# Mixture-of-experts feed-forward: small powers between blocks of scatters in place of memsets between transfers

**Profiler page.** How to read it: one execution, slowest core, us unless ns; L and a number is a source line. 1 busy time by engine, 2 the same in 40 slices (tenths; PEclk the granted TensorE clock), 3 DMA queues, 4 the chain that set the end, 5 groups by cost and what they waited for, 6 DMA issues and landing times.

```text
span 1434.7 us, 23386 instructions
## 1 busy us (share of the span) xinstructions
PE 1280.3 (89%) x6904; PEld 1104.1 (77%) x6904; DVE 895.4 (62%) x2190; ACT 626.3 (44%) x1088; POOL 972.8 (68%) x1340
## 2 busy tenths in 40 slices
PE   5697999999997699999999999896888999999990
PEld 5596888888875578888888888786776878888870
DVE  5666532354649997878878787776647522354553
ACT  2143334444334456566565665553242324434420
POOL 3578882385878497887979788630785882484876
PEclk9799999999998899999999999998988999999995
DMA  9975575587763201000000100111624575687753
GB/s 357 405 278 171 185 259 197 189 273 250 251 227 128 92 2 36 25 31 16 31 16 29 44 0 30 58 55 52 272 99 172 190 241 191 215 273 232 230 176 113
DMA packets 86919, 218.43 MB, mean 152 GB/s; under 512 B 16272, under 2 KB 28560, under 8 KB 85904
## 3 DMA queue, kind: packets, MB, share of 16 engines
q1 hardware_dynamic: 62224, 149.82, 29.4%
q0 software_dynamic: 24576, 67.14, 14.7%
HBM read 109.43 MB, written 107.48 MB: 151 GB/s over the span
## 4 chain that ended last, share of the span: by engine, by line
PE 56%; DVE 19%; issue 10%; POOL 8%; DMA 4%; ACT 3%; DVEq 0%; POOLq 0%; SPq 0%; ACTq 0%; another core or an unknown queue 0%
PE ps L1088 13%; PE ps L1122 9%; PE ps L1093 6%; POOL f_gbuf L500 5%; PE ps L1056 5%; PE ps L2060 4%; PE ps L2062 4%; PE ps L2061 4%; DVE at_xs L1860 3%; PE ps L2121 3%; PE ps L1072 2%; DMA f_gbuf<-yg,f_rows 2%; PE ps L1104 1%; PE ps L2122 1%; PE ps L2110 1%
## 5 line engine op out<-in xcount | busy, mean ns | idle before, releaser
L500 POOL DMA_INDIRECT f_gbuf<-yg,f_rows x256 | 269.6, 1053 | 186.6 <-DMA yg<-f_yo 123.4
L474 POOL DMA_INDIRECT xg<-f_xn,f_rows x256 | 251.7, 983 | 114.2 <-DVE f_rows L776 60.3
L1088 PE MATMUL ps<-f_wgu,f_xT 128*128 x1248 | 296.8, 381 | 1.9 <-DVE f_hT L829 1.9
L1088 PEld LDWEIGHTS ps<-f_wgu,f_xT 128*128 128x128 f32 x1248 | 226.4, 192 | 26.3 <-issue 2.1
L825 DVE TENSOR_TENSOR f_h<-ps,f_sg 128x256 f32<-128x256 f32 x156 | 66.0, 423 | 232.7 <-ACT f_sg L553 232.0
L553 ACT ACTIVATE f_sg<-ps 128x256 f32<-128x256 f32 x156 | 59.8, 383 | 321.8 <-PE ps L1088 321.8
L849 DVE SCALAR_TENSOR_TENSOR f_xin<-f_gbuf,f_w,f_xin 128x256 f32<-128x256 f32 x256 | 128.4, 502 | 75.8 <-DMA f_gbuf<-yg,f_rows 68.7
L1122 PE MATMUL ps<-f_wd,f_hT 128*128 x624 | 162.5, 383 | 8.2 <-DVE f_hT L833 8.0
L1093 PE MATMUL ps<-f_xT,f_wgu_sh 128*128 128x256 f32 x512 | 135.3, 419 | 25.1 <-DVE f_hT L829 25.0
L1860 DVE SCALAR_TENSOR_TENSOR at_xs<-at_raw,at_taps,at_xs 128x512 f32<-128x512 f32 x136 | 136.3, 1004 | 6.7 <-POOL at_xs L1511 4.0
L540 ACT COPY f_xT<-ps 128x512 f32<-128x512 f32 x212 | 123.1, 581 | 38.7 <-PE ps L1056 21.2
(11 more groups left out here) (258 smaller groups left out, 2713.9 us busy)
## 6 DMA issues: line engine op xcount, KB each, us to landing
f_xq<-xg SPq DMA_DIRECT2D x78, 512.0 KB, 4.4
yg<-f_yo SPq DMA_DIRECT2D x156, 256.0 KB, 3.0
xg<-f_gbuf SPq DMA_DIRECT2D x39, 512.0 KB, 6.7
f_wgu<-in_gate_up SPq DMA_DIRECT2D x4, 1280.0 KB, 15.1
f_xin<-in_x SPq DMA_DIRECT2D x8, 512.0 KB, 7.1
xg<-f_xn,f_rows POOLq DMA_INDIRECT x256
f_gbuf<-yg,f_rows POOLq DMA_INDIRECT x256, 3.7
x<-f_xin SPq DMA_DIRECT2D x8, 512.0 KB, 3.9
```

What stands on the lines that cost most here:

```text
L474: G.indirect_dma_start(xg[0:USED[g] * P, :], bass.IndirectOffsetOnAxis(ap=rows[g][:, b, k:k + 1], axis=0), xn[:, SUB * TILE0[g] + b, :], N ...
L500: G.indirect_dma_start(gbuf[:, n % GBUF, k, :], None, yg[0:USED[g] * P, :], bass.IndirectOffsetOnAxis(ap=rows[g][:, b, k:k + 1], axis=0), ...
L1088: last = T.matmul(gu_ps[:, j % 2, s * 2 * P:(s + 1) * 2 * P], x_of(k, s, d), weight(wgu[:, :, d, :], experts[s]), start=(d == 0), stop=(d ...
```

**Starting point.**

| what | value |
|---|---|
| median of 3 runs | 1432.57 us (1432.1 to 1438.31) |
| profiled execution, own time | 1436.71 us |
| its span | 1434.7 us |
| TensorE matmul busy | 1280.3 us (89%) |
| GpSimd busy | 972.8 us (68%) |
| scatters, 256 | 251.7 us busy, mean 983 ns |
| gathers, 256 | 269.6 us busy, mean 1053 ns |
| memsets of `idle`, 384 | 47.1 us busy, mean 123 ns |
| second feed-forward: GpSimd's wait for row indices before its second group | 14.32 us, until 1089.93 |
| first feed-forward: the same wait | 1.39 us, until 121.69 |
| last group's gathers | 1385.75 to 1426.39 (starts) |

**Task.**

```python
x = x + 0.5 * ffn(_layernorm(x))

def _moe_forward(hidden_states, ...):
    tidx, tw = _route(x, router_weight, e_bias)            # 4 of 16 experts for each token
    g = jnp.einsum('th,eih->tei', x, gate_w)
    u = jnp.einsum('th,eih->tei', x, up_w)
    h = jax.nn.silu(g) * u
    yo = jnp.einsum('tei,ehi->teh', h, down_w)
    combine = jnp.zeros((T, E), tw.dtype).at[jnp.arange(T)[:, None], tidx].add(tw)
    routed = jnp.einsum('te,teh->th', combine, yo)
    shared = _mlp(hidden_states, sh_gate_w, sh_up_w, sh_down_w)
    return routed + shared
```

**Change tried.** The memsets between the transfers of a block go, in the scatters and in the gathers. `rest()` now computes a power of one column (1.0 to the -0.5), and stands before a block of scatters: before every second block of the first group, before every block but the first in the second and third groups. Between gathers nothing stands any more.

```diff
-RESTS = 6 * NB
+REST_SCATTER = (2, 1, 1)
...
-    idle = sb("idle", [P, RESTS])
+    idle = sb("idle", [P, 2 * NB])
...
         def rest():
 
-            G.memset(idle[:, rests[0]:rests[0] + 1], 0.0)
+            G.tensor_tensor(idle[:, rests[0]:rests[0] + 1], ones_m[:, 0:1], half_neg[:, 0:1], ALU.pow)
             rests[0] += 1
 
         def scatter(g, b):
+            if b and b % REST_SCATTER[g] == 0:
+                rest()
             for k in range(4):
                 G.indirect_dma_start(xg[0:USED[g] * P, :], bass.IndirectOffsetOnAxis(ap=rows[g][:, b, k:k + 1], axis=0),
                                      xn[:, SUB * TILE0[g] + b, :], None, bounds_check=USED[g] * P - 1,
                                      oob_is_err=False).then_inc(scattered[g], 16)
-                if k < 3:
-                    rest()
...
                                          bass.IndirectOffsetOnAxis(ap=rows[g][:, b, k:k + 1], axis=0),
                                          bounds_check=USED[g] * P - 1,
                                          oob_is_err=False).then_inc(gathered[n % GBUF], 16)
-                    if k < 3:
-                        rest()
```

**Predicted.** GpSimd's busy share never bounds the kernel; waits for its scatters or gathers matter. Memsets give 0, the second feed-forward's second group adds 6.1 us: 1432.6 + 6.1 = 1438.7, taken as 1438 us, range 1429 to 1444.

**Outcome.** Run time stayed within half a per cent, up by 0.36%.

The changed kernel took 1441.14 us (median of 13 runs, 1438.03 to 1442.48), the kernel before 1435.69 us in the 13 runs beside it: ratio 1.0036, 95% interval 1.0024 to 1.0048, so some 5 us slower (3.4 to 6.9). The profiled execution has a span of 1439.1 us against 1434.7, 4.4 us more, at a granted clock of 0.954 against 0.956.

What follows compares the result with a forecast made beforehand.

Steps and rivals of the forecast that it cites:

- The memsets cost nothing: GpSimd's scatters and gathers: removing 384 memsets changes nothing, since the 0.30 us between two transfers passes anyway.
- Each power adds 0.55 us: GpSimd, before scatter blocks: a 665 ns power plus 0.19 us widens a gap from 0.30 to 0.86 us.
- Only one group counts: Second feed-forward's second scatter group: its 6.1 us lie on the path; the other groups' delays are hidden.
- The load waits for the scatters already before the change: Second feed-forward, second group: load at 1152.96 goes out when the last scatter, started at 1150.38, has landed.
- the prediction's way to 1428 us: Runs of four transfers: gap 0.19 instead of 0.30 us, saving 4 us in second group's scatters, 2.6 in last gathers.
- All of the delay goes to the end: Second feed-forward, second group: TensorE already waits 3.56 us for its load, so 6.1 us go fully to the end.
- The sum: Whole kernel: 1432.6 + 6.1 = 1438.7 us, taken as 1438.

**Why the prediction was right, with readings wrong on the way and one term mis-sized.**

The main cause: eleven powers stand between the blocks of the second scatter group of the second feed-forward, and TensorE's next input is loaded only when exactly those scatters have landed. Before, they landed about 0.1 us (an estimate) ahead of the moment when the load could leave anyway, so nearly nothing of the delay is hidden. They delay the group's load by 5.8 us (1158.78 against 1152.96), TensorE's wait grows from 3.56 to 7.83 us, and the time by a ratio of 1.0036 (interval 1.0024 to 1.0048). With these eleven powers alone the ratio was 1.0045 (1.0029 to 1.0061); with every other power kept and these taken out it was 1.0008 (0.9993 to 1.0023); with them doubled it was 1.0071 (1.0045 to 1.0097).

- **The memsets cost nothing: right.** This was read from one pair of gaps in the trace before: 1.28 us from scatter to scatter with a memset between, 1.27 without. With all memsets out and no powers in, the kernel took 0.9997 of the time before (0.9985 to 1.0009). Scatters kept 1.28 us and gathers 1.30. 47.1 us of busy time disappeared and became idle time: 0.12 us of memset and 0.19 us of idle gave way to 0.30 us of idle.
- **Each power adds 0.55 us: right in mechanism, and close because two errors cancel.** The term took 665 ns, from the attention's powers of one column; in this place they took 596 ns on average, 0.07 us less. The transfer right behind a power is longer than the others, 1.04 us against 0.97, 0.07 us that the term left out. Together: 0.59 + 0.18 - 0.30 + 0.07 = 0.54 us. The group's scatters stretched by 5.84 us, 0.53 us for each of eleven, where 6.1 in all was forecast.
- **Only one group counts: right in the result, with gaps in the reasons.** For the first group of the second feed-forward the prediction said that its 2.8 us vanish in GpSimd's wait for row indices. Its scatters ended only 1.5 us later, because part went into a wait for VectorE's variances, which shrank from 2.55 to 1.27 us. The wait for indices shrank from 14.32 to 12.93 us, and the second group began at 1090.04 against 1089.93. The prediction overlooked that TensorE waits for this group's own load: that wait grew from 1.65 to 3.00 us. It cost nothing, since TensorE had to wait for VectorE a little later; behind that it was 0.12 us late, as it was before the wait. In the first feed-forward the prediction set a delay of 7.5 us of the second group against a slack of 8.1, just covered. The delay was 6.7 us (last scatter at 188.97 against 182.25), but the load left only 3.99 us after that scatter's start, where the prediction's 1.6 us from the end of its row make 2.58. So the slack was used up, and SyncE waited 0.4 us for the scatters; TensorE's wait grew by 0.1 us, from 1.71 to 1.82. For the third groups SyncE waited in neither kernel, as forecast.
- **The load waits for the scatters already before the change: wrong, and by luck without effect.** The prediction read it from times that lie close together, the last scatter's start at 1150.38 and the load at 1152.96; its 1.6 us for landing are the distance from the end of that scatter's row to the load, and so rest on this reading too. The chain of the kernel before comes to the load by a store at 1152.54 that waited for ScalarE; the load followed it in SyncE's queue by 0.42 us, as it did in both kernels without powers in this group. Where SyncE waits for this group's scatters, the load leaves 2.44 to 2.45 us after the last scatter's start; before it was 2.58 us. The slack was thus about 0.1 us and not nothing. Had it been 6 us, the same reasoning would have forecast a loss that doesn't come. By the same chain a faster scatter would gain nothing at this load, though the prediction's way to 1428 us counted 4 us for it; no run made the scatters faster.
- **All of the delay goes to the end: this is the term that was mis-sized.** The load left 5.8 us later, but TensorE went on only 4.4 us later, because a late load landed faster: 5.40 us from its issue to TensorE's start before, 4.00 us in the changed kernel. It shows in every run: 5.42 and 5.37 us where the load left early, 4.33 and 4.05 us where it left late. The 4.4 us then stayed about as they were: 3.8 us at TensorE's next block (1168.10 against 1164.28), 4.3 us at the last gather. One could think of the store: an early load is issued 0.42 us behind a store of outputs, a late one 5 us or more behind the last store. That alone doesn't explain it: in the first feed-forward of the kernel before, the second group's load is issued 0.44 us behind a store too, and TensorE starts 4.19 us after it. The cause stays open.
- **The sum.** A step of 6.1 us was forecast. The profiled executions differ by 4.4 us and the medians by 5.45 us; the interval of the ratio, 3.4 to 6.9 us, holds all three. The forecast of 1438.7 us, rounded to 1438, lies 2.4 us below the measured 1441.14, although its step was 0.7 us too large: it started from 1432.6, the median of three runs, and beside the change the kernel before took 1435.69.

The way to the other side that the prediction named, runs of transfers with a gap shorter than 0.30 us, is shown not to exist: in the kernel without powers and memsets the gap is 0.30 to 0.31 us through the last 32 gathers and through the second group's scatters.

A scatter's row in the timeline isn't its transfer. In the changed kernel, where SyncE waits for it, the last scatter's row ends at 1157.31 (1156.33 + 0.98), and the load leaves at 1158.78, 1.5 us later. The Trainium skill, page "Perfetto Trace Analysis", section "DMA Instruction — SWDGE (GPSIMD)", says that such a row ends when descriptors are generated and not when data has moved; this trace agrees, by those 1.5 us, and by 3.0 us in the first feed-forward (189.94 to 192.96).

**What to carry to other kernels.**

An instruction between two transfers is free as long as it fits into the gap that passes anyway, and removing it then brings nothing, however much busy time it has; look for a pair of transfers in the trace that already lack it, and compare their starts. Once it is longer than the gap, count it, and ask which group of transfers somebody waits for: of 46 added powers 35 cost nothing that could be measured, and the other 11 cost the whole 5 us. The chain that ended last names candidates, not prices: in the kernel with those 35 powers and without the 11, scatters hold 6% of it, as in the slower one. Ask at each group what its first reader does next, since a longer wait there can be made up by the wait behind it. Before taking two close times for cause and effect, read in the chain what released the later one: here a store stood between them, and only because the slack was about 0.1 us did the short cut come out right. And don't carry the time to land from one place to another: here it was 2.45 us in one and 3.99 in the other.

**What the runs showed of the hardware that was not expected.**

- GpSimd needs 0.30 us between the ends and starts of two indirect transfers of 128 rows, be there nothing or a memset of 0.12 us between them. Runs of four, and in the last group of gathers runs of thirty-two, keep it.
- Behind a power the idle time is 0.18 us, not 0.30, and the next transfer takes 1.04 us instead of 0.97. This holds behind a single power and behind a pair.
- A second power right behind the first adds 0.51 us, less than the 0.59 us of one alone.
- The second group's first load of 512 KB in the second feed-forward, issued 0.42 us behind a store of 256 KB, let TensorE start after 5.37 to 5.42 us, and issued 5 us or more behind the last store after 4.00 to 4.33 us. In the first feed-forward, 0.44 us behind a store, it was 4.19 us. Why isn't shown.
- From the last scatter's start to the load that waited for it passed 2.44 to 2.45 us in the second feed-forward, and 3.51 to 3.99 us in the first, in the three kernels with powers there.
- After TensorE had waited 3.56 and 3.53 us its granted clock was 0.50 of full speed (1.2 GHz), and eight matmuls took 3.62 us; after 3.58 us, in the execution without powers, it was 1.00 (2.4 GHz), and they took 1.89 us. After 7.83 us it was 0.50, and they took 3.62 us, no longer than after the short waits.
- A power of one column took 596 ns on average here; in the attention the same shape averaged 665 ns.
